# An attention and mixture-of-experts layer: the order of small VectorE, ScalarE and TensorE steps between two attention rounds

### Which function is being tuned?

```
x = x + xattn(ctx, adj_raw=layernorm(x))           # x: 4 x 512 x 512, ctx: 4 x 512 x 128
  sim  = mean over 4 heads of Q K^T, scaled
  A    = sigmoid(sim) * (sim >= the 153rd largest of its row)
  out  = (1-gamma) * layernorm(x) + gamma * (A + A^T) / 2
x = x + moe(layernorm(x))
  scores = sigmoid(rows @ router_w)                # 32 experts in 8 groups
  4 best groups by their two best biased scores; 8 best experts in those; shares normalised, times 2.5
  routed = sum over the 8 experts of share * down(silu(gate) * up)
  shared = sw_down(silu(rows @ sw_gate) * (rows @ sw_up))
```

### Which lines change?

- The matmul that sums the missed rows runs right behind gate and up, ahead of the product with the mixed weights; the turn of the found slots and the copy of its table come later. VectorE's last product of the shared expert moves ahead of the branch on the missed rows.
- `find_keys`: the base of an expert's keys goes from 256 to 2048 apart, so three operations on the column counts go away; the parity of the tile is taken from the key with one operation more, and the dispatch reads the parity of the full tiles. In rounds 1 and 2 `find_keys` runs before the moments of the similarities, where VectorE waited for the squares.
- The three variances (new rows, next entry's x, next similarities) go through one root. The first counts all come after it.
- The routed shares are one operation on 128 x 128 in place of four on 128 x 32.
- The first mark runs ahead of the low halves of the rows.

```diff
 find_keys:
-            ch.step(v.tensor_copy(cm_i[:, :, :], ranks[:, 1, :, :]))
-            ch.step(v.tensor_scalar(cm_i[:, :, :], cm_i[:, :, :], P - 1, None, ALU.bitwise_and))
-            ch.step(v.tensor_copy(key[:, :, :], cm_i[:, :, :]))
+            ch.step(v.tensor_tensor(key[:, :, :], ranks[:, 1, :, :], slot_basef[:, :].unsqueeze(1).to_broadcast([P, RT, E]), ALU.add))
             ch.step(v.tensor_tensor(key[:, :, :], key[:, :, :], ranks[:, 0, :, :], ALU.add))
             dve.sem_inc(S["ranks_used"], 1)
-            ch.step(v.tensor_tensor(key[:, :, :], key[:, :, :], slot_basef[:, :].unsqueeze(1).to_broadcast([P, RT, E]), ALU.add))
...
-            ch.step(v.tensor_scalar(key8i[:, :, :], key8[:, :, :], -1.0, None, ALU.add))
-            ch.done(v.tensor_scalar(key_p[:, :, :], key8i[:, :, :], P - 1, None, ALU.bitwise_and))
-            ch.step(v.tensor_scalar(key8i[:, :, :], key8i[:, :, :], 7, None, ALU.arith_shift_right))
+            ch.step(v.tensor_scalar(slot[:, :, :], key8[:, :, :], -1.0, None, ALU.add))
+            ch.done(v.tensor_scalar(key_p[:, :, :], slot[:, :, :], P - 1, None, ALU.bitwise_and))
+            ch.done(v.tensor_scalar(odd_i[:, :, :], slot[:, :, :], 7, 1, ALU.arith_shift_right, ALU.bitwise_and))
+            ch.step(v.tensor_scalar(key8i[:, :, :], slot[:, :, :], 11, 1, ALU.arith_shift_right, ALU.logical_shift_left))
             ch.done(v.tensor_copy(in_tile[:, :, :], key_p[:, :, :]))
-            ch.step(v.tensor_copy(part_of[:, :, :], key8i[:, :, :]))
+            ch.step(v.tensor_tensor(part_of[:, :, :], key8i[:, :, :], odd_i[:, :, :], ALU.add))
 TensorE, each round:
                         s_gate_up(pe, p, 3)
-                    if p >= 1:
-                        turn_found(pe, p - 1)
+                    pe.wait_ge(S["few_ready"], b + 1)
+                    nc.tensor.matmul(bank[MISC][0:1, FEW], ones[:, 0:1], few[:, :], start=True, stop=True).then_inc(S["few_summed"], 1)
                     if b + 1 < B:
                         mixed(b + 1)
-
-                    pe.wait_ge(S["few_ready"], b + 1)
+                    if p >= 1:
+                        pe.wait_ge(S["adj_ready"], RT * b + 1)
+                        turn_found(pe, p - 1)
+                    adjacency_T(b)
                     if p >= 1:
                         pe.wait_ge(S["tab_ready"], p)
-                    nc.tensor.matmul(bank[MISC][0:1, FEW], ones[:, 0:1], few[:, :], start=True, stop=True).then_inc(S["few_summed"], 1)
-                    adjacency_T(b)
 ScalarE, each round:
-                    if p >= 1:
-                        copy_table(act, p - 1)
                     if more:
                         mixed(b + 1)
                     if p >= 0:
                         s_high(act, p, 3)
+                    if p >= 1:
+                        copy_table(act, p - 1)
                     if more:
                         similarities(b + 1)
                         squares(b + 1)
-                        nth += 1
-                        root(nth, slice(1, 3))
-                        counts(b + 1, 0, first)
                     nth += 1
-                    root(nth, slice(0, 1))
+                    root(nth, slice(0, 3 if more else 1))
                     if more:
-                        counts(b + 1, 0, second)
+                        counts(b + 1, 0, range(RT))
                         counts(b + 1, 1, first)
 VectorE, each round:
                     ch.step(v.tensor_scalar(missed_i[:, :], missed[:, :], -1.0, float(N), ALU.mult, ALU.add))
+                    if p >= 0:
+                        s_product(dve, p, 3)
...
-                    if p >= 0:
-                        s_product(dve, p, 3)
...
                     if more:
                         x_moments()
+                    ch.settle()
+                    for i in range(RT):
+                        ch.done(v.bn_aggr(mv[:, 0, i, :], st6[:, i, :]))
+                    if more:
+                        if p >= 0:
+                            find_keys(dve, ch, p)
                         sim_moments(b + 1)
-                        nth += 1
-                        variances(nth, slice(1, 3))
-                    ch.settle()
-                    for i in range(RT):
-                        ch.done(v.bn_aggr(mv[:, 0, i, :], st6[:, i, :]))
+                    nth += 1
+                    variances(nth, slice(0, 3 if more else 1))
+                    if p >= 0:
+                        s_add(dve, p, 0)
                     if more:
                         dve.wait_ge(S["sqrt_ready"], nth)
                         first_guess(b + 1)
-                    nth += 1
-                    variances(nth, slice(0, 1))
-                    if p >= 0:
-                        s_add(dve, p, 0)
                     inverse_stds(nth, slice(0, 2 if more else 1))
...
-                    for i in range(RT):
-                        t = v.tensor_scalar(route[:, b * RT + i, :], wsel[:, i, :], wsum[:, i:i + 1], ROUTED_SCALE / W_SCALE, ALU.mult, ALU.mult)
-                        if i < RT - 1:
-                            ch.done(t)
-                    t.then_inc(S["routed"], 1)
+                    v.scalar_tensor_tensor(route[:, b * RT:(b + 1) * RT, :], wsel[:, :, :], ROUTED_SCALE / W_SCALE,
+                                           wsum[:, :].unsqueeze(2).to_broadcast([P, RT, E]), ALU.mult, ALU.mult).then_inc(S["routed"], 1)
...
                         s_add(dve, p, 1)
-                        find_keys(dve, ch, p)
+                        if not more:
+                            find_keys(dve, ch, p)
+                        mark(dve, p, 0)
...
-                        for g in range(2 if more else RT):
+                        for g in range(1, 2 if more else RT):
                             mark(dve, p, g)
 dispatch, VectorE:
+                    ch.done(v.tensor_scalar(odd_full[:, :], full_i[:, :], 1, None, ALU.bitwise_and))
                     ch.step(v.tensor_copy(full[:, :], full_i[:, :]))
+                    ch.step(v.tensor_copy(odd[:, :], odd_full[:, :]))
...
-                    for j in range(2):
-                        ch.done(v.tensor_scalar(target[:, j * B:(j + 1) * B], full[:, :], st[:, 0:1], float(j), ALU.add, ALU.add))
+                    ch.step(v.tensor_scalar(full[:, :], full[:, :], st[:, 0:1], None, ALU.add))
+                    ch.done(v.tensor_tensor(target[:, 0:B], full[:, :], odd[:, :], ALU.add))
+                    ch.done(v.scalar_tensor_tensor(target[:, B:2 * B], full[:, :], 1.0, odd[:, :], ALU.add, ALU.subtract))
```

More of the change, by code:

```diff
@@ L140, in xattn_moe_kernel @@
         mark_q = early("mark_q", [P, RT, TOP_EXPERTS, 2 * E], F16)
-        cm_i = early("cm_i", [P, RT, E], I32)
+        slot = early("slot", [P, RT, TOP_EXPERTS], I32)
+        odd_i = early("odd_i", [P, RT, TOP_EXPERTS], I32)
         key = early("key", [P, RT, E])
@@ L551, in _ @@
                 ch.done(nc.gpsimd.memset(before[:, :], 1.0))
-                ch.done(nc.gpsimd.iota(slot_base[:, :], [[2 * P, E]], base=1, channel_multiplier=0))
+                ch.done(nc.gpsimd.iota(slot_base[:, :], [[TT * P, E]], base=1, channel_multiplier=0))
                 ch.done(nc.gpsimd.iota(row_id[:, :], [[P, TT]], base=1, channel_multiplier=1))
@@ L978, in update @@
                         x_moments()
-                        sim_moments(b + 1)
-                        nth += 1
-                        variances(nth, slice(1, 3))
                     ch.settle()
@@ L985, in update @@
                     if more:
+                        if p >= 0:
+                            find_keys(dve, ch, p)
+                        sim_moments(b + 1)
+                    nth += 1
[3 more added lines that the diff above has]
+                    if more:
                         dve.wait_ge(S["sqrt_ready"], nth)
                         first_guess(b + 1)
-                    nth += 1
-                    variances(nth, slice(0, 1))
-                    if p >= 0:
-                        s_add(dve, p, 0)
                     inverse_stds(nth, slice(0, 2 if more else 1))
@@ L1133, in xattn_moe_kernel @@
         full = sb("full", [P, B])
+        odd = sb("odd", [P, B])
+        odd_full = sb("odd_full", [P, B], I32)
         st = sb("st", [P, 1])
```

### What did one profiled run look like?

The page is one execution under the profiler, slowest core; times in us unless marked ns, Lnnn a source line. Parts: engine busy times, 40 slices in busy tenths (PEclk is TensorE's granted clock), DMA queues, the critical chain, the costliest instruction groups (busy, mean ns, idle before and its releaser), DMA issues.

```text
span 1007.7 us, 21989 instructions
## 1 busy us (share of the span) xinstructions
PE 905.1 (90%) x4596; PEld 489.2 (49%) x4597; DVE 576.2 (57%) x1285; ACT 501.0 (50%) x994; POOL 448.7 (45%) x348
## 2 busy tenths in 40 slices
PE   4358798897969999999999999999999999999994
PEld 1143354544534555555555555555555555555542
DVE  5868798897886443446353455444455555463321
ACT  4376482752224444456454464545556455464331
POOL 1131011110033566555656665646465564566653
PEclk8569878898879999999999999999999999999998
DMA  4122021111228678878878888887788888787864
GB/s 155 42 80 80 1 85 54 43 46 42 93 84 270 155 177 191 184 170 222 185 168 192 180 186 196 169 221 171 175 219 204 234 187 235 174 187 127 147 114 77
DMA packets 90268, 149.25 MB, mean 148 GB/s; under 512 B 9649, under 2 KB 46769, under 8 KB 90225
## 3 DMA queue, kind: packets, MB, share of 16 engines
q0 software_dynamic: 33120, 80.64, 40.3%
q1 hardware_dynamic: 57104, 68.13, 21.2%
HBM read 101.55 MB, written 47.20 MB: 148 GB/s over the span
## 4 chain that ended last, share of the span: by engine, by line
PE 58%; issue 4%; DVE 3%; ACTq 2%; ACT 2%; DVEq 2%; POOL 0%; POOLq 0%
PE bank L258 49%; PE bank L1490 5%; PE bank L1481 3%; ACTq L1158 1%; ACT gu L240 1%; DVEq L1158 1%; DVE hid L1391 1%; DVE gu L247 1%; DVE mark_p L400 0%; DVE mark_q L407 0%; DVE dn L250 0%; ACTq L240 0%; DVEq L247 0%; DVE hid L309 0%; POOL out_dram L1201 0%
## 5 line engine op out<-in xcount | busy, mean ns | idle before, releaser
L258 PE MATMUL bank<-gu,xgT 128*128 x1764 | 404.8, 379 | 1.4 <-issue 1.4
L1201 POOL DMA_INDIRECT out_dram<-y,ids_i x145 | 236.4, 1630 | 233.3 <-DMA out_dram<-y,ids_i 120.5
L1383 DVE TENSOR_TENSOR xgT<-bank,xgT 128x512 f16<-128x512 f32 x148 | 102.2, 691 | 283.2 <-ACT xgT L1244 233.8
L258 PEld LDWEIGHTS bank<-gu,xgT 128*128 128x128 f16 x1764 | 172.4, 98 | 176.9 <-issue 1.6
L258 PE MATMUL bank<-dn,hT 128*128 x870 | 211.7, 379 | 0.8
L1189 POOL DMA_INDIRECT xg<-xrows,ids_i x153 | 167.0, 1092 | 68.3 <-issue 42.4
L1244 ACT CAST xgT<-bank 128x512 f16<-128x512 f32 x148 | 86.9, 588 | 135.6 <-issue 128.5
L1269 ACT ACTIVATE y<-bank 128x512 f32<-128x512 f32 x145 | 87.2, 601 | 110.1 <-PE bank L258 93.0
L258 PEld LDWEIGHTS bank<-dn,hT 128*128 128x128 f16 x870 | 84.9, 98 | 75.3 <-issue 7.8
L1250 ACT ACTIVATE silu<-bank 128x256 f32<-128x256 f32 x147 | 56.1, 382 | 97.7 <-PE bank L258 85.4
L1391 DVE SCALAR_TENSOR_TENSOR hid<-bank,xg,silu 128x256 f32<-128x256 f32 x147 | 70.6, 480 | 59.1 <-ACT silu L1250 52.7
(11 more groups left out here) (217 smaller groups left out, 793.4 us busy)
## 6 DMA issues: line engine op xcount, KB each, us to landing
stage_gu<-in_L_ffn_w_gate_dram SPq DMA_DIRECT2D x32, 512.0 KB
stage_gu<-in_L_ffn_w_up_dram SPq DMA_DIRECT2D x32, 512.0 KB
stage_dn<-in_L_ffn_w_down_dram SPq DMA_DIRECT2D x32, 512.0 KB
x_sb<-in_x_dram SPq DMA_DIRECT2D x4, 1024.0 KB, 6.7
xrows<-adj SPq DMA_DIRECT2D x4, 1024.0 KB, 4.2
out_dram<-acc SPq DMA_DIRECT2D x4, 1024.0 KB, 4.6
xg<-xrows,ids_i POOLq DMA_INDIRECT x153
out_dram<-y,ids_i POOLq DMA_INDIRECT x145
```

The source lines that it names most:

```text
L258: last = nc.tensor.matmul(out_ap, stationary(a, c), moving(w, c), start=(c == 0 and (a, w) == parts[0]), stop=(c == chunks - 1 and (a, w) ...
L1201: g_.indirect_dma_start(out, bass.IndirectOffsetOnAxis(ap=ids_i[:, t:t + 1], axis=0), y[:, t % YS, :], None, compute_op=ALU.add).then_inc( ...
L1383: v.tensor_tensor(xgT[:, s, 1, :, :], bank[XB[s]][:, :].rearrange("p (k t) -> p k t", k=KC), xgT[:, s, 0, :, :], ALU.subtract).then_inc(S[ ...
```

### What were the times without the change?

| | us |
|---|---|
| median of 3 runs | 1015.3 |
| lowest and highest run | 1013.11, 1016.45 |
| the profiled execution's own time | 1009.42 |
| its span in the profile | 1007.7 |
| TensorE (PE) busy | 905.1 (90%) |
| VectorE (DVE) busy | 576.2 (57%) |
| ScalarE (ACT) busy | 501.0 (50%) |
| GpSimd (POOL) busy | 448.7 (45%) |

### Did it help?

Run time stayed within half a per cent, down by 0.48%.

| | before | after |
|---|---|---|
| median of 11 runs, us | 1015.3 | 1009.33 |
| lowest and highest run, us | 1009.13, 1017.5 | 1005.28, 1013.47 |
| the profiled execution, us | 1009.42 | 1008.62 |
| its span, us | 1007.7 | 1006.7 |
| ratio of the times | | 0.9952, 95% interval 0.9935 to 0.9969 |

A forecast was written before the change was run, and what follows sets the result against it. Attention rounds and dispatch were taken as bound by TensorE, VectorE and ScalarE waiting in turn, the expert loop untouched. Gains 1.5 + 0 + 2.0 + 0.5 + 2.0 = 6.0 us, less half a microsecond: 1009.8 us, range 1005.5 to 1014.

The forecast's parts named there:

- With one root for three variances round 0's wait goes: Round 0: normalised rows no longer wait 1.61 us for a second root behind two ScalarE counts; about 1.5 us gained.
- Root and keys together are even in rounds 1 and 2: Rounds 1 and 2: the key search overflows the wait for squares, delaying root and counts; with the single root, net 0.
- The sum of missed rows gives 1 us in each of rounds 2 and 3: Rounds 2 and 3: TensorE's sum, moved ahead of the turn and the 1.02 us product, gives 1 us each.
- The shared product in the gap gives 0.5 us: Shared product moved into the 0.92 us gap after the missed sum: 0.5 us in round 2, taken back in round 3.
- Last round and dispatch give 2 us: Last round and dispatch: shorter key search 0.8 then up to 1.7 us, shares 0.4, odd-tile operations cost 0.5; about 2 us.
- The way to the other side: Rounds 1 and 2: early key search delays counts and TensorE by 1 us or more, tail gains become waits; about 1016 us.

### Why was the prediction right, and where it was wrong?

The forecast was 1009.8 us; 1009.33 us were measured, 0.9952 of the kernel before (0.9935 to 0.9969). The main cause is the single root for three variances. Done alone in the kernel before it gave 0.9954, and on the trace it brought the last round's normalised rows from 207.1 to 203.1 us, counted from round 0's sum of missed rows; the whole change has them at 203.5 us. With the root taken out of the change and all else kept, they came at 207.5 us and the time was 0.9978 (0.9961 to 0.9994). Point by point:

- "With one root for three variances round 0's wait goes, about 1.5 us." Right for the rows: the normalised rows of round 0 came 1.5 us earlier (22.78 to 21.28), because the reciprocal no longer waits 1.61 us for a root that stands behind two counts. But that is not a gain of the kernel: by round 1's sum of missed rows only 0.56 us of it was left (63.82 to 63.26), since TensorE ran 24 matmuls ahead of it at a granted clock of 0.77 in place of 1.00 and took 6.94 us for them in place of 5.34. With the single root alone nothing of it was left there (63.99 us). What the root is worth to the kernel came in the next two rounds.
- "Root and keys together are even in rounds 1 and 2." The sum was about right, by two terms much larger than the prediction's words suggest. The root alone gave another 2.6 us from round 0's rows to round 2's (1.4 to 4.0). With the key search and the first mark put back in their old places the last round's rows came at 200.2 us in place of 203.5, so on these traces moving them cost 3.3 us, 0.9 of it in the clock of TensorE's similarities. The move looked nearly free because VectorE waited 2.17 us for the squares there. But the search takes about 2.5 us at that place, so the moments of the similarities now wait for it, and the root, the first guess and the four counts behind it start later: the root of round 1 at 19.45 us behind the sum of missed rows, 18.98 with the search put back.
- "The sum of missed rows gives 1 us in each of rounds 2 and 3." Mis-sized: with the sum put back behind the other two steps, 0.3 us were lost by round 1's normalised rows, 1.2 by round 2's and 1.4 by round 3's. In round 3 VectorE still waits 1.88 us for it, because TensorE is at gate and up until then.
- "The shared product in the gap gives 0.5 us." This step failed, in sign. With the product back in its old place, behind the threshold, round 2's rows came at the same time (145.5 us) and the last round's 1.4 us earlier. The gap is not free: from the last cast to the threshold in round 3 it is 1.55 us with the product in it, 1.38 us with the product put back, and 1.01 us in the kernel before. And an earlier product starts GpSimd's subtraction beside the threshold, where one of four operations took 1642 ns in place of 742.
- "Last round and dispatch give 2 us." This step failed: it took VectorE to run almost without gaps there, and VectorE waited 1.99 us for TensorE's ranks already before. From the last round's normalised rows to the last step on the list of row numbers it was 53.83 us before and 53.40 us after: 0.4 us. The key search is 1.0 us shorter, not up to 1.7: GpSimd's subtraction now meets its last multiplication, which took 0.88 us in place of 0.29. And what VectorE saves goes into waits for TensorE, whose 48 matmuls of gate and up take 10.52 us there in both kernels: VectorE waits 2.52 us for the ranks in place of 1.99, and 0.62 us for the starts of the tiles, for which it did not wait before.
- The way to the other side that the prediction named was that the key search ahead of the variances delays the counts, and that the gains of the tail end in waits for TensorE; then about 1016 us. Both happened, at 3.3 us and at 0.4 us in place of 2. The time came out faster because the root gave more than the prediction counted on in rounds 1 and 2.

The Trainium skill, "SBUF — State Buffer", section "Who interferes with whom", says that a VectorE instruction with two inputs in SBUF contends with a GpSimd instruction that reads SBUF, and calls the ports that they share an exclusive lock. The trace agrees that they contend: the thresholding operation reads two tiles from SBUF and took 0.90 us longer beside the subtraction, and the subtraction took 1.57 us in place of 1.16.

So the total was right in part by luck. The product was 1.9 us too high, the tail 1.6, the rounds' root and keys 0.7 and the missed sum 0.6. What the runs give for the terms (4.0 for the root, 1.4 for the missed sum, 0.6 for the shorter key search and shares, 0.4 for the tail, less 3.3 for the moved key search and mark and 1.4 for the product) adds up to 1.7 us, and the traces show 4.0. Where the other 2.3 us come from stays open: the parts may gain only together, or single executions may differ by so much. With the key search and the first mark back in their places in rounds 1 and 2 the list came at 253.6 us in place of 256.9. That suggests what the change leaves to gain, but the times do not confirm it: the ratio was 0.9914 (0.9884 to 0.9945), and this interval overlaps that of the change.

### What carries over to other kernels?

A small result that several consumers wait for should not stand in a queue behind longer work: here a second root of 0.2 us, queued behind two counts, held up the main chain in three rounds. A wait that is filled must be longer than what fills it, and what the moved work sets off on other engines has to be read with it: a product moved ahead of the threshold put a GpSimd subtraction beside VectorE's critical operations. And a term worked out from one engine's shorter run counts only as far as the next wait: in the last round most of such gains ended in waits for TensorE, and most of round 0's gain was lost to TensorE's granted clock before round 1.

### What did the hardware show that was not expected?

- VectorE and GpSimd stretch each other by amounts that matter at this scale: 742 to 1642 ns for one VectorE operation, 1.16 to 1.57 us for the GpSimd one. GpSimd's four scalings of the next entry's x went from 3.09 to 6.5 us in rounds 1 and 2 with VectorE's first mark and low halves beside them; with the mark and the key search back in their old places they took 3.1 us again.
- Coming early did not always pay, because of TensorE's clock. With the shared product alone put back, TensorE reached its last gate and up early, waited 3.02 us for an addition, and ran the next 24 matmuls at a mean granted clock of 0.66: 8.22 us in place of 5.34. With the single root done alone they took 7.03 us after a wait of 2.09 us. The wait alone does not decide it: 24 matmuls of gate and up in round 0 of the kernel before took 5.34 us after a wait of 3.52 us, and in the changed kernel 6.94 us after 2.64 us. What decides it stays open.
